# One-core recurrent block with routed experts: input stage of the first block in two halves, weight loads cut by first use, and new orders on every engine

**Profiler page.** The page is one execution under the profiler, slowest core; times in us unless marked ns, Lnnn a source line. Parts: engine busy times, 40 slices in busy tenths (PEclk is TensorE's granted clock), DMA queues, the critical chain, the costliest instruction groups (busy, mean ns, idle before and its releaser), DMA issues. The chain is left out here.

```text
span 122.1 us, 2157 instructions
## 1 busy us (share of the span) xinstructions
PE 110.1 (90%) x624; PEld 86.8 (71%) x624; DVE 101.9 (84%) x247; ACT 93.0 (76%) x188; POOL 54.6 (45%) x61
## 2 busy tenths in 40 slices
PE   4965899999999999999799969999999999997970
PEld 4954669544644666655499969998789897996960
DVE  0789980999999999999999999999997577480892
ACT  4054897889889799957599974987998967779720
POOL 6299400006879878850600005140018978877200
PEclk9999679999999999999999999999999999999999
DMA  3999998000011000005217651011111114103022
GB/s 88 254 262 352 352 321 255 6 0 16 27 43 41 32 22 15 14 9 144 79 11 244 141 173 32 8 48 27 27 27 32 40 43 117 35 22 100 9 86 86
DMA packets 15099, 11.11 MB, mean 91 GB/s; under 512 B 1292, under 2 KB 13606, under 8 KB 14960
## 3 DMA queue, kind: packets, MB, share of 16 engines
q1 hardware_dynamic: 14064, 9.67, 26.6%
q0 software_dynamic: 1024, 1.30, 3.9%
HBM read 8.36 MB, written 3.41 MB: 96 GB/s over the span
## 5 line engine op out<-in xcount | busy, mean ns | idle before, releaser
L349 POOL DMA_INDIRECT slot_rows<-xn,slot x16 | 20.9, 1308 | 19.4 <-DVE slot L1241 14.9
L332 POOL TENSOR_TENSOR rstd<-var_eps,minus_half 128x4 f32<-128x4 f32 x12 | 14.8, 1253 | 24.3 <-DVE var_eps L1378 21.8
L359 POOL DMA_INDIRECT moe<-y_rows,slot x16 | 16.9, 1055 | 14.6 <-issue 14.6
L601 PEld LDWEIGHTS bank<-wts,hid 128*128 128x128 f32 x128 | 15.4, 192 | 1.7 <-ACT hid L924 1.2
L601 PE MATMUL bank<-wts,hid 128*128 128x128 f32 x128 | 15.8, 276 | 0.7 <-ACT hid L924 0.7
L504 PE MATMUL bank<-hid,wts 128*128 128x512 f32 x32 | 14.4, 592 | 0.0
L1160 DVE SCALAR_TENSOR_TENSOR mixed<-diff,par,hT 128x512 f32<-128x512 f32 x20 | 14.1, 743 | 0.1
L438 PE MATMUL bank<-mixed,wts 128*128 128x512 f32 x24 | 11.3, 599 | 0.3 <-DVE mixed L1160 0.3
L886 ACT ACTIVATE e_hid<-bank,par 128x160 f32<-128x160 f32 x32 | 10.6, 410 | 0.8 <-PE bank L534 0.8
L919 ACT ACTIVATE hid<-bank 128x512 f32<-128x512 f32 x16 | 9.5, 593 | 1.8 <-PE bank L480 1.7
L534 PE MATMUL bank<-kT,w_sb 128*128 128x160 f32 x64 | 10.7, 299 | 0.0
(11 more groups left out here) (132 smaller groups left out, 259.6 us busy)
## 6 DMA issues: line engine op xcount, KB each, us to landing
w_sb<-w_dram SPq DMA_DIRECT2D x16, 256.0 KB, 5.3
wts<-weights_dram SPq DMA_DIRECT2D x1, 1152.0 KB, 8.3
x_sb<-x_dram SPq DMA_DIRECT2D x3, 256.0 KB, 4.1
out_dram<-x_sb SPq DMA_DIRECT2D x3, 256.0 KB
slot_rows<-zeros SPq DMA_DIRECT2D x1, 640.0 KB, 9.7
mixed<-slot_rows SPq DMA_DIRECT2D x1, 640.0 KB, 4.7
y_rows<-y_sb SPq DMA_DIRECT2D x8, 80.0 KB, 1.7
x_sb<-x_dram SPq DMA_DIRECT2D x2, 128.0 KB, 2.4
```

Of the source, the lines that this page charges most:

```text
L332: nc.gpsimd.tensor_tensor(rstd[:, n, tls(b)], var_eps[:, n, tls(b)], minus_half[:, :], ALU.pow).then_inc(done, 1)
L349: nc.gpsimd.indirect_dma_start(slot_rows, bass.IndirectOffsetOnAxis(ap=slot[:, t:t + 1], axis=0), xn[:, t, :], None, bounds_check=SLOTS - ...
L359: nc.gpsimd.indirect_dma_start(moe[:, t, :], None, y_rows, bass.IndirectOffsetOnAxis(ap=slot[:, t:t + 1], axis=0), bounds_check=SLOTS - 1, ...
L601: last = nc.tensor.matmul(ffn_out_bank[b][:, t * P:(t + 1) * P], hid[:, b % 2, c, t * P:(t + 1) * P], weight("ffn_wv", c), start=(c == 0 a ...
```

**Old kernel.**

| | us |
|---|---|
| median of 3 runs (lowest to highest) | 125.88 (125.05 to 127.88) |
| the profiled execution, its own time | 123.86 |
| its span in the trace | 122.1 |

**Computes.**

```python
xn = _layernorm(x)
# s: the recurrent branch
h  = layer_norm(xn, ln_att_g, ln_att_b);  sx = time_shift(h)
k  = (h * mix_k + sx * (1 - mix_k)) @ wk          # v with mix_v and wv
r  = sigmoid((h * mix_r + sx * (1 - mix_r)) @ wr)
x2 = xn + (r * wkv(decay, first, k, v)) @ wo      # wkv: scan along the sequence
h  = layer_norm(x2, ln_ffn_g, ln_ffn_b);  sx = time_shift(h)
kf = square(relu((h * ffn_mix_k + sx * (1 - ffn_mix_k)) @ ffn_wk))
rf = sigmoid((h * ffn_mix_r + sx * (1 - ffn_mix_r)) @ ffn_wr)
s  = x2 + rf * (kf @ ffn_wv)
# g: the gate from routed experts with a capacity
eid   = argmax(softmax(xn @ router_w + router_b))
rank  = position of the token among those of its expert, in token order
valid = rank < 160
buf[eid, rank] += xn * valid                       # 8 x 160 places
y     = relu(buf @ w1 + b1) @ w2 + b2              # per expert
yov   = relu(xn @ ow1 + ob1) @ ow2 + ob2           # overflow layer
g     = silu(where(valid, y[eid, rank], yov))
out   = x + s * g
```

**Modification.** The input stage works on five parts instead of four blocks: the first block is cut into two parts of two tiles. The two reciprocal roots of a part (for `xn` and for `h`) become one GpSimd instruction. The weight load of 1,152 KB and the early one of 192 KB become four, placed between the loads of x, with `ow1` first. The overflow layer leaves out the first tile, whose 128 tokens always have a place. The last block's output product is made in two halves in two banks, so that each half can be released by itself. A few small matmuls on zeros stand between stages of the start (12 ahead and 3 between, where 15 stood ahead). All PSUM bank assignments and the order of stages on all engines are new.

```diff
+    PARTS = [slice(0, 2), slice(2, 4), slice(4, 8), slice(8, 12), slice(12, 16)]
+        def over_cols(b):
+            return slice(P if b == 0 else 0, NB)
...
-WARM_UP = 15
+WARM_UP = 12
... # loads
-            sp.dma_start(x_sb[:, tls(1), :], x_tiles[:, tls(1), :]).then_inc(x_loaded[1], 16)
             sp.dma_start(par[:, :], params).then_inc(s["params_loaded"], 16)
-            for b in range(2, BLOCKS):
-                sp.dma_start(x_sb[:, tls(b), :], x_tiles[:, tls(b), :]).then_inc(x_loaded[b], 16)
-            sp.dma_start(wts[:, 0:EARLY_WEIGHTS], weights[:, 0:EARLY_WEIGHTS]).then_inc(s["early_weights_loaded"], 16)
-            sp.dma_start(wts[:, EARLY_WEIGHTS:], weights[:, EARLY_WEIGHTS:]).then_inc(s["weights_loaded"], 16)
+            load_x(tls(1), x_loaded[1])
+            load_weights("ow1", "ow1", s["ow1_loaded"])
+            load_x(tls(2), x_loaded[2])
+            load_weights("wk", "wr", s["projections_loaded"])
+            load_x(tls(3), x_loaded[3])
+            load_weights("ow2", "ow2", s["ow2_loaded"])
+            load_weights("wo", "ffn_wv", s["weights_loaded"])
... # GpSimd
+            def input_roots(i):
+                ts = PARTS[i]
+                pool.wait_ge(s["x_var_eps"], i + 1)
+                pool.wait_ge(s["h_var_eps"], i + 1)
+                nc.gpsimd.tensor_tensor(rstd[:, 0:2, ts], var_eps[:, 0:2, ts], minus_half[:, :, 0:ts.stop - ts.start],
+                                        ALU.pow).then_inc(s["x_rstd"], 1)
... # TensorE, overflow layer
+                if b < SPLIT_FROM:
+                    cols = over_cols(b)
+                    pe.wait_ge(s["xnT_ready"], b + 2)
+                    nc.tensor.matmul(over_hidden_bank[n][:, cols], weight("ow1", c), xnT[:, b * NB + cols.start:(b + 1) * NB],
+                                     start=True, stop=True).then_inc(s["over_hidden_done"], 1)
...
-                    last = nc.tensor.matmul(over_out_bank[b][:, :], weight("ow2", c), hid[:, b % 2, c, :], start=(c == 0),
+                    last = nc.tensor.matmul(over_out_bank[b][:, cols], weight("ow2", c), hid[:, b % 2, c, cols], start=(c == 0),
... # TensorE, end
-            ffn_out(3, 0, s["ffn_gated"], 2)
-            ffn_out(3, 1)
-            ffn_out(3, 2)
-            ffn_out(3, 3)
+            last_out(0, 0, s["ffn_gated"], 2)
+            last_out(0, 1, s["rf_ready"], 4)
...
+            last_out(3, 0)
+            last_out(3, 1)
... # ScalarE, start
             h_normalise(0)
-            copy_h(0)
-            copy_xn(0)
             split_ow1()
-            split_wk()
             h_normalise(1)
-            copy_xn(1)
-            copy_xn(2)
+            copy_xn(0)
+            copy_xn(1)
+            copy_h(0)
+            copy_h(1)
+            overflow_relu(0, 0)
+            copy_xn(2)
+            split_wk()
+            xn_a(1)
...
... # ScalarE, end
             ffn_relu(2, 3)
-            ffn_tanh(3)
-            ffn_relu(3, 0)
-            gate_silu(2)
-            ffn_square(2, 2)
             ffn_square(2, 3)
+            gate_silu(2)
+            ffn_relu(3, 0)
+            ffn_square(3, 0)
             ffn_relu(3, 1)
...
... # VectorE, start (whole order up to the slots)
             x_stats(0)
             x_stats(1)
+            xn_normalise(0)
             h_offset(0)
             x_stats(2)
-            xn_normalise(0)
+            h_offset(1)
+            xn_normalise(1)
             x_stats(3)
-            xn_normalise(1)
-            h_offset(1)
             xn_normalise(2)
+            x_stats(4)
             xn_normalise(3)
-            wk_low()
             h_offset(2)
             shift_diff(0)
+            xn_b(1)
+            xn_normalise(4)
+            mix_k(0)
+            mix_r(0)
             h_offset(3)
+            h_offset(4)
+            mix_v(0)
             ow1_low()
-            mix_r(0)
-            mix_v(0)
-            mix_k(0)
+            shift_diff(1)
             route_choose()
-            shift_diff(1)
+            mix_k(1)
+            mix_r(1)
+            route_slots()
             shift_diff(2)
             mix_v(1)
-            mix_r(1)
-            route_slots()
...
```

More of the change, by code:

```diff
@@ L210, in banks @@
             return [bank[int(n)] for n in digits]
[L212 to L229, removed]
+        turn_xn_bank = banks("23634")
+        turn_h_bank = banks("14533")
+        k_bank = banks("6674")
+        v_bank = banks("4425")
+        r_bank = banks("7753")
+        over_hidden_bank = banks("5721062570324176")
+        over_out_bank = banks("1604")
+        over_turn_bank = banks("5316")
+        turn_slots_bank = banks("025")
+        hidden_bank = banks("34170235172345123672345130671204")
+        y_bank = banks("46052552")
+        y_turn_bank = banks("07074606")
+        att_bank = banks("7667")
+        turn_h3_bank = banks("4136")
+        ffn_hidden_bank = banks("7473261327542675")
+        ffn_gate_bank = banks("1041")
+        ffn_out_bank = banks("503")
+        last_out_bank = banks("01")
+        logits_bank, rank_bank = banks("05")
         block = ctx.enter_context(nc.Block())
@@ L235, in _, with load_x, load_weights @@
         def _(sp):
-            sp.dma_start(x_sb[:, 0:2, :], x_tiles[:, 0:2, :]).then_inc(s["first_tiles_loaded"], 16)
-            sp.dma_start(x_sb[:, 2:CHUNK, :], x_tiles[:, 2:CHUNK, :]).then_inc(x_loaded[0], 16)
-            sp.dma_start(x_sb[:, tls(1), :], x_tiles[:, tls(1), :]).then_inc(x_loaded[1], 16)
-            sp.dma_start(par[:, :], params).then_inc(s["params_loaded"], 16)
-            for b in range(2, BLOCKS):
-                sp.dma_start(x_sb[:, tls(b), :], x_tiles[:, tls(b), :]).then_inc(x_loaded[b], 16)
-            sp.dma_start(wts[:, 0:EARLY_WEIGHTS], weights[:, 0:EARLY_WEIGHTS]).then_inc(s["early_weights_loaded"], 16)
-            sp.dma_start(wts[:, EARLY_WEIGHTS:], weights[:, EARLY_WEIGHTS:]).then_inc(s["weights_loaded"], 16)
+            def load_x(tiles, arrived):
+                sp.dma_start(x_sb[:, tiles, :], x_tiles[:, tiles, :]).then_inc(arrived, 16)
+            def load_weights(first, last, arrived):
+                cols = slice(wcol[first][0], wcol[last][1])
+                sp.dma_start(wts[:, cols], weights[:, cols]).then_inc(arrived, 16)
+            load_x(slice(0, 2), s["first_tiles_loaded"])
+            load_x(slice(2, CHUNK), x_loaded[0])
+            sp.dma_start(par[:, :], params).then_inc(s["params_loaded"], 16)
+            load_x(tls(1), x_loaded[1])
[5 more added lines that the diff above has]
+            load_weights("wo", "ffn_wv", s["weights_loaded"])
             def load_w1(e):
@@ L415, in turn_xn, with turn_h @@
                     pe.wait_ge(*free)
-                pe.wait_ge(s["xn_ready"], CHUNK * (b + 1))
-                for t in range(CHUNK):
-                    last = nc.tensor.transpose(turn_xn_bank[b][:, t * P:(t + 1) * P], xn[:, b * CHUNK + t, :], ident[:])
+                ts = PARTS[i]
+                pe.wait_ge(s["xn_ready"], ts.stop)
+                for n, t in enumerate(range(ts.start, ts.stop)):
+                    last = nc.tensor.transpose(turn_xn_bank[i][:, n * P:(n + 1) * P], xn[:, t, :], ident[:])
                 last.then_inc(s["xn_turned"], 1)
-            def turn_h(b, *free):
-                if b == 0:
+            def turn_h(i, *free):
+                if i == 0:
                     pe.wait_ge(s["ident_ready"], 1)
@@ L426, in turn_h @@
                     pe.wait_ge(*free)
-                pe.wait_ge(s["h_ready"], CHUNK * (b + 1))
-                for t in range(CHUNK):
-                    last = nc.tensor.transpose(turn_h_bank[b][:, t * P:(t + 1) * P], h_tok[:, b % 2, t, :], ident[:])
+                ts = PARTS[i]
+                pe.wait_ge(s["h_ready"], ts.stop)
+                for n, t in enumerate(range(ts.start, ts.stop)):
+                    last = nc.tensor.transpose(turn_h_bank[i][:, n * P:(n + 1) * P], h_tok[:, t // CHUNK % 2, t % CHUNK, :],
+                                               ident[:])
                 last.then_inc(s["h_turned"], 1)
             def project(name, mixed_n, ready, done, out, b, *free):
-                pe.wait_ge(s["early_weights_loaded"], 16)
+                pe.wait_ge(s["projections_loaded"], 16)
                 if free:
@@ L454, in route_logits @@
                     pe.wait_ge(*free)
-                pe.wait_ge(s["xnT_ready"], b + 1)
+                pe.wait_ge(s["xnT_ready"], i + 1)
                 at = pcol["router_w"][0]
-                for t in range(b * CHUNK, (b + 1) * CHUNK):
+                for t in range(PARTS[i].start, PARTS[i].stop):
                     last = nc.tensor.matmul(logits_bank[:, 0:E * TILES].rearrange("p (e t) -> p e t", e=E)[:, :, t],
@@ L460, in route_logits, with keep_warm @@
                 last.then_inc(s["logits_done"], 1)
+            def keep_warm(n):
+                for _ in range(n):
+                    nc.tensor.matmul(logits_bank[:, NB - P:NB], zeros[:], zeros[:], start=True, stop=True)
```

(226 more changed lines are left out.)

470 lines of the change are left out of this document (190 added, 280 removed).

**Outcome.** The edit cost 3.1% of the run time.

The changed kernel takes 129.0 us (median of 4 runs, 128.13 to 129.77) beside 125.47 us for the kernel before. The ratio is 1.031, with a 95% interval of 1.018 to 1.044: it is slower, outside the forecast range; whether by more than 2% the interval does not settle. The profiled execution has a span of 126.3 us (122.1 before), 128.13 us by its own time.

The account below looks back on a forecast made before the run. It took waits at the start, VectorE and TensorE both practically full in the middle, and TensorE full toward the end as the bounds. Gains of 2.0 + 0.9 + 0.3 = 3.2 us, less some new waits, gave 122.9 us (119.8 to 125.9).

Parts of the forecast that it names:

- The start: Input stage: early `ow1` and first tiles turned before late weights spare VectorE's 3.19 us wait; net about 2 us earlier.
- The step that failed: From routing to scatters: VectorE and the scatters should stand about 2 us earlier, counted as 2.0 us in the sum.
- TensorE's lighter load: TensorE's overflow products: a quarter off four is 1.0 us, the second layer at most as much, up to 2 us.
- The end: Kernel's end: two ScalarE squares no longer behind the third gate, 0.9 us; last product in two banks, 0.3 us.
- The slower way that it named: Full middle: value projections behind the overflow layer delay expert buffer some 4 us, about 128.7 us; slower by over 2% 0.09.

**Why the prediction was wrong.**

**Main cause.** The changed kernel is slower because the new VectorE order puts eleven 512-column instructions with two SBUF inputs in one row, and one of GpSimd's indirect transfers (the 16 scatters into the expert buffer) did not get through while the row ran. The slots (each token's place in the expert buffer) were ready 3.8 us earlier (23.64 against 27.40 us), but the 16 scatters took 32.6 us from first to last instead of 25.5 us, and 5.4 of these 7.1 us came in a single one. The expert buffer's load was therefore issued at 58.3 us instead of 55.0 us, and experts, gathers and the end followed. That is 3.3 of the 4.2 us by which the profiled span grew; the other 0.9 us came in the gathers, which took 22.4 us from the first start to the last instead of 21.5, and no run took that apart. With four 128x1 instructions put into that row and nothing else changed, that scatter took 1.55 us instead of 6.36 and the kernel 125.14 us instead of 129.0, the same as the kernel before (ratio 0.996, 0.988 to 1.003). With 18 of them spread over the scan stretch eleven of the 16 scatters took about 1 us, TensorE no longer waited for the buffer and the kernel took 120.02 us, 0.963 of the kernel before.

**The start: mechanism right, size low.** The prediction said that early weights and an unblocked ScalarE list would bring the routing and the scatters forward by about 2 us. The choice of experts began 2.5 us earlier (18.48 against 21.02 us), and the slots were ready 3.8 us earlier, also because two shifts (1.29 us) no longer stand between the two.

**The step that failed: that the scatters gain what the start gains.** The prediction let VectorE and the scatters "stand about 2 us earlier" together and so took the time from the slots to the expert buffer's load as fixed. It was 27.6 us before and 34.7 us after, so a gain of 3.8 us became a loss of 3.3. The sum counted waits on semaphores and full engines, and no term stood for one engine slowing another without a semaphore.

**TensorE's lighter load: true, but off the path.** TensorE's busy time fell from 110.1 to 108.1 us, as forecast (up to 2 us). It did not show in the time, as TensorE then stood 8.2 us waiting for the buffer.

**The end: not gained.** The prediction gave 0.9 us for taking two of ScalarE's squares from behind the third gate, which waits for a gather, and 0.3 us for the last output in two banks. From the start of the last gather to the end it was 9.4 us before and 9.4 us after: the new ScalarE list put the fourth gate ahead of the last ReLU and square, where it waited 1.58 us for the gathers, and the last products behind it 1.49 us.

**The slower way that it named was half right.** It said that a late expert buffer and the serial gathers behind it could cost some 4 us, for 128.7 us. The place and the size fit (129.0 us). The cause was another: it blamed the value projections moved behind the overflow layer, but the last of all projections had started by 48.7 us, well ahead of the last scatter at 56.2 us, and GpSimd's scatters were held by VectorE's row. That the figure came so close is luck.

**The stalls seen after were consequences.** VectorE's wait of 7.7 us for an attention product looks like a fault of the TensorE list. With that product moved ahead of the buffer's turns the kernel still took 127.97 us, since VectorE then waited 7.7 us for an inverse that ScalarE makes behind the same buffer. A filler of small matmuls in TensorE's wait gave 128.25 us, but it ended 4.2 us before the buffer came and the clock fell all the same, so the price of the clock alone was not measured.

**What to carry to other kernels.**

When an order on VectorE changes beside indirect transfers of GpSimd, read the duration of each transfer against what VectorE runs at that moment: before this change they already spread from 0.97 to 2.01 us without any semaphore between the two engines. Price a serial chain (slots, scatters, buffer, experts, gathers) by its stages and ask of each whether it stays as long when its start moves; a head start is worth what its slowest later stage lets through. If a transfer is held, break up the row of long two-input instructions that runs beside it, even with a useless short one: 18 of them, at about 0.07 us each on VectorE, took the kernel from 129.0 to 120.0 us.

**What the runs showed of the hardware that was not expected.**

In the changed kernel a row of VectorE instructions of 512 columns with two SBUF inputs each held an indirect transfer across nine boundaries between instructions, for 5.4 us in excess of its usual 1.0 us. A 128x1 instruction put into the row ended the hold, with one SBUF input (the transfer then took 1.55 us and ended 0.93 us after that instruction began) as with two (1.56 us and 0.94 us). The Trainium skill, "SBUF — State Buffer", section "Who interferes with whom", says that a VectorE instruction with two SBUF inputs contends with a GpSimd instruction that reads SBUF. The long row, 6.36 us for a transfer that takes its places from a tile in SBUF, agrees with that. In these traces the hold went on from one instruction to the next, and a short instruction ended it even with two inputs.

Not every two-input row holds a transfer so long. In the changed kernel VectorE ran nine such instructions of 512 columns without a break from 23.67 to 29.52 us (two shifts and seven mixes), and three scatters that started within them took 1.56, 1.41 and 1.01 us; the last two, and the last four mixes:

```profile
26.40 1.41 POOL L364 DMA_INDIRECT slot_rows<-xn,slot  x1 [0.31 <-issue]
28.11 1.01 POOL L364 DMA_INDIRECT slot_rows<-xn,slot  x1 [0.30 <-issue]
26.87 2.73 DVE L1216 SCALAR_TENSOR_TENSOR mixed<-diff,par,hT 128x512 f32<-128x512 f32 x4
```

In the kernel before, six instructions of nearly the same stages as in the held row stood 0.60 us apart from 48.13 to 51.75 us, and two scatters that started within them took 0.97 and 1.50 us:

```profile
49.30 0.97 POOL L349 DMA_INDIRECT slot_rows<-xn,slot  x1 [0.30 <-issue]
50.57 1.50 POOL L349 DMA_INDIRECT slot_rows<-xn,slot  x1 [0.30 <-issue]
```

So neither the two inputs nor the length of the row alone decides. What makes the difference was not tried and stays open.
